# Local attention taken batch by batch with small conditioning matrices, and recurrence biases put into PSUM

## The chip, the core and the metric

One core of one Trainium2 chip runs the whole program. The metric is the device time of one execution in microseconds. The engines are TensorE (PE, with its weight loads shown as PEld), VectorE (DVE), ScalarE (ACT), GpSimd (POOL) and SyncE (SP), and the DMA queues.

## What is computed

A two-layer network on `x` of 8 batches, 256 positions and 128 features, all float32. Only two of its parts bear on this change. The first is local attention with 16 heads of 64 features, in which each position sees one conditioning key and three neighbouring keys:

```python
q = (x @ WQ_w + WQ_b).reshape(Bx, Lx, nh, d)
k = (x @ WK_w + WK_b).reshape(Bx, Lx, nh, d)
ak = (ax @ WK_w + WK_b).reshape(Bx, 1, nh, d)
av = (ax @ WV_w + WV_b).reshape(Bx, 1, nh, d)
k_shift = ...            # keys at t-1, t, t+1, zero beyond the ends
K = concat([ak, k_shift]); V = concat([av, k_shift])
alphas = softmax(einsum('blhd,blhjd->blhj', q, K) / sqrt(d))
att = einsum('blhj,blhjd->blhd', alphas, V)
return att @ WO_w + WO_b
```

The second is a gated recurrence of 256 steps:

```python
r = sigmoid(xr_t + h @ W_hr)         # xr, xz, xn = x @ W + b, with b_ir, b_iz, b_in
z = sigmoid(xz_t + h @ W_hz)
n = tanh(xn_t + r * (h @ W_hn + b_hn))
h_new = (1.0 - z) * n + z * h
```

Between them lies linear attention (and the residual `x + ...`), after them a routed feed-forward layer, and then a second layer with a scan, another attention and a mixture of experts.

## The kernel before

Each engine has its own queue, written out by hand in the order in which it runs; semaphores join them. The stages follow one another, each in a block that all engines leave before the next begins.

**Layout.** `setup` transposes `x` into `xT`, features on partitions, tokens ordered by position and then batch, so that a neighbour in time is 8 columns away.

**`local_attention`.** Tokens come in two halves of 1024, and the 1024 inner features in 8 slices `c` of 128 (two heads), which gives 16 units `u`. Of a unit, PE projects `q` and `k` in pieces of 512 columns plus one of 8 for the edge (L276), ACT keeps them with their biases (L363, L366), and DVE forms four products of 1024 elements: q with the conditioning key (L430) and with three shifts of `k` (L433). The score sums are 32 matmuls (L288): each takes 128 tokens of a product as weights (the stationary operand) and streams `headsel`, 128 columns of which two hold ones, so that all sums of the unit gather in one PSUM tile `sc`, tokens on partitions. DVE then makes the softmax in ten small instructions a unit (L443 to L468), ending in a split of the probabilities into three bf16 parts; PE transposes these (L299) and spreads them over the features with the 0/1 matrix `pick` (L310), eight times a unit, into two PSUM buffers `bc`. DVE multiplies each by values (L478 conditioning, L482 keys), adds four terms (L489, L493), and PE projects the result out (L318) with the sum in `y_ps`. DVE works one unit ahead with the products: its order is products of `u+2`, the last sum of `u-1`, four terms and two more, the softmax of `u+1`, a sum, two terms.

**`linear_attention`** reads `yB` batch by batch, and at its end adds the residual `xT` (L762).

**`gru_scan`.** Per step three matmuls of 8 columns (L898) add `h @ W` to what `inputs` (L867) has put in PSUM for 16 steps: x times three weights, and one matmul with one row (`ones_row`) as the moving operand for the bias b_hn. ACT makes `reset` (sigmoid, L951), `fresh` (sigmoid of the negative, L953) and the first half of `mix` (tanh, L956), each with a bias tile; DVE makes `narg` (L990, waits for `reset`), the second half of `mix` (L993, waits for `fresh`) and the new state `hist` (L997, waits for both). PE fills the rest of a step with matmuls on nothing but `identb` (`fill`, L886): `units` of 128 columns, normally 16, fewer where the step has other work. The four `inputs` of the next group of 16 steps lie in steps 11 to 14 of a group:

```python
for s in range(T):
    pe.wait_ge(state, s + 1)
    ...                                  # three matmuls, r, n, z
    elif g + 1 < GROUPS and 0 <= k - FEED < 4:
        inputs(g + 1, k - FEED)
        units = 12
    fill(units)
```

Of the kernel before, what the change touches and what calls it, by code (L numbers as in the profile page):

```python
# [40 lines left out]
E = 8  # L41
# [8 lines left out]
for _name, _count in (("bq", NC), ("bk", NC), ("bv", NC), ("bo", 1), ("bout", 1), ("alpha", 1),  # L50
                      ("lq1", 1), ("lk1", 1), ("lq2", 1), ("lk2", 1), ("b1", E * NF), ("cond", B),
                      ("router", E), ("gate", E), ("gir", 1), ("giz", 1), ("gin", 1)):
    ROWS[_name] = (_at, _count)
    _at += _count
# [7 lines left out]
def allocate(nc, ctx):  # L62
# [12 lines left out]
    n.gru_b = sb("gru_b", [1, P])  # L75
# [17 lines left out]
    n.later_loads = 16 * 13  # L93
# [3 lines left out]
def setup(nc, n, a, wq, wk, wv, wo):  # L97
# [4 lines left out]
             ("lq2", a["L1_attn_lambda_q2"]), ("lk2", a["L1_attn_lambda_k2"]),  # L102
             ("gir", a["L0_cond2_b_ir"]), ("giz", a["L0_cond2_b_iz"]), ("gin", a["L0_cond2_b_in"])]
    with ExitStack() as local:
# [9 lines left out]
        with nc.Block() as block:  # L114
# [13 lines left out]
            def _(act):  # L128
# [41 lines left out]
def local_attention(nc, n, a, yB, wq, wk, wv, wo, wqkv, wout):  # L170

    HALF = TOK // 2
    HB = HALF // P
    SH = B
    KW = HALF + 2 * SH
    UNITS = 2 * NC
    J = 4
    with ExitStack() as local:
        def sb(name, shape, dt=F32):
            return local.enter_context(nc.sbuf_tensor(name, shape, dt))  # L180

# [4 lines left out]

        headsel = sb("headsel", [P, 2 * P])
        pick = sb("pick", [24, J, 2, HD], BF16)  # L190
        akT, avT = sb("akT", [P, NC, B]), sb("avT", [P, NC, B])
        qb = [sb(f"qb{i}", [P, HALF]) for i in range(4)]
        kb = [sb(f"kb{i}", [P, KW + SH]) for i in range(4)]
        prod = [sb(f"prod{i}", [P, J, HALF]) for i in range(2)]
        s_max, s_sum, s_rec = (sb(k, [P, HB * 2]) for k in ("s_max", "s_sum", "s_rec"))
        s_sh, s_exp, prob, rest1, rest2 = (sb(k, [P, HB * 2, J]) for k in ("s_sh", "s_exp", "prob", "rest1", "rest2"))
        parts = [sb(f"parts{i}", [P, HB, 3, 2 * J], BF16) for i in range(2)]
        probT = [sb(f"probT{i}", [24, HALF], BF16) for i in range(2)]
        term = [sb(f"term{i}", [P, J, 512]) for i in range(2)]
        pair = [sb(f"pair{i}", [P, 2, 512]) for i in range(2)]  # L200
        att = [sb(f"att{i}", [P, 512]) for i in range(2)]
        y_ps = [local.enter_context(nc.psum_tensor(f"y_ps{i}", [P, 512], F32)) for i in range(2)]
        pj = [local.enter_context(nc.psum_tensor(f"pj{i}", [P, 512], F32)) for i in range(2)]
        bc = [local.enter_context(nc.psum_tensor(f"bc{i}", [P, 512], F32)) for i in range(2)]
        sc = local.enter_context(nc.psum_tensor("sc", [P, P // (2 * J), J, 2], F32))
        tr = local.enter_context(nc.psum_tensor("tr", [24, HALF], BF16))

        const_a = sem("const_a"); const_done = sem("const_done")
        cond_proj = sem("cond_proj"); cond_kept = sem("cond_kept")
        proj_done = sem("proj_done"); proj_kept = sem("proj_kept")  # L210
        prod_v = sem("prod_v")
        score_done = sem("score_done"); soft = sem("soft"); exp_done = sem("exp_done")
        parts_done = sem("parts_done"); turned = sem("turned"); turned_kept = sem("turned_kept")
# [4 lines left out]
        def pieces(u):  # L218
            h, c = divmod(u, NC)
            t0 = h * HALF  # L220
            k0 = 0 if h == 0 else t0 - SH
            return ([("q", t0, 0, 512), ("q", t0 + 512, 512, 512)]
                    + [("k", k0, SH, 512), ("k", k0 + 512, SH + 512, 512), ("k", k0 + 1024, SH + 1024, SH)])


        def key(u, j, at, width):
            base = (u // NC) * SH + (j - 1) * SH + at
            return kb[u % 4][:, base:base + width]

        with nc.Block() as block:  # L230

            @block.sync
            def _(sp):
# [5 lines left out]
                sp.dma_start(n.gru_b[:, :], a["L0_cond2_b_hn"].rearrange("(r d) -> r d", r=1)).then_inc(n.load_later, 16)  # L239
# [6 lines left out]
            def _(pool):  # L246
                pool.memset(pick[:, :, :, :], 0.0).then_inc(const_a, 1)
                for part in range(3):
                    pool.wait_ge(const_a, part + 1)
                    pool.affine_select(out=pick[:, :, :, :], in_=pick[:, :, :, :], compare_op=ALU.not_equal, fill=1.0,  # L250
                                       base=-8 * part, pattern=[[-1, J], [-J, 2], [0, HD]],
                                       channel_multiplier=1).then_inc(const_a, 1)

            @block.tensor
            def _(pe):
# [7 lines left out]
                pe.wait_ge(cond_kept, 2)  # L263
                pe.wait_ge(const_done, 2)
                pe.wait_ge(const_a, 4)

                def project(u, i):
                    if u >= UNITS:
                        return
                    c = u % NC  # L270
# [2075 lines left out]
```

## Time and profile before

| | |
|---|---|
| median of 3 runs | 1704.32 us (1698.82 to 1705.1) |
| profiled execution, its own time | 1703.82 us |
| its span | 1702.1 us |
| mean granted clock of TensorE | 0.931 of full |
| busy: PE, PEld, DVE, ACT, POOL | 91%, 65%, 45%, 37%, 8% |

How to read it: the span runs from the first to the last instruction, and the execution's own time is 1.7 us longer. A busy share is an average over stages that have different limits, and the fill matmuls count as busy PE; what a stage costs is read from its own stretch. The granted clock is 1.0 at 2.4 GHz and 0.5 at 1.2 GHz. An engine's idle time matters only where another engine does not set the pace.

### The profile page before, as it was taken

Reading aid. Unit: us, or ns where it says so; the run is one execution under the profiler, and the core shown is the slowest. Engines: PE = TensorE matmul, PEld = TensorE weight load, DVE = VectorE, ACT = ScalarE, POOL = GpSimd, SP = SyncE. Lnnn points to the kernel's source line nnn. Section 1 sums busy time; section 2 is a strip of 40 time slices with the busy share of each in tenths; the row PEclk is TensorE's granted clock in tenths of the full one; section 3 lists DMA queues with packets and bytes.
Section 4 is the critical chain, followed back from the end, with each engine's and each line's share of the span. In section 5 each row is a group of like instructions: output and inputs, shape, how many; then the busy total and the mean of one; then the engine's idle time right before and its main releaser. Section 6 shows DMA issues by size and latency. Waiting matters only on the chain. (4 is left out here: it accounts for less than half of the span.)

```text
span 1702.1 us, 28619 instructions
## 1 busy us (share of the span) xinstructions
PE 1544.6 (91%) x10754; PEld 1104.7 (65%) x10754; DVE 759.0 (45%) x2445; ACT 635.5 (37%) x2046; POOL 129.7 (8%) x179
## 2 busy tenths in 40 slices
PE   7999989879999899999999986769999999866995
PEld 5666655537777666666666662558888888654663
DVE  2777668755445333333333327123333333565223
ACT  3211212135555344444444430214344444523442
POOL 0000000000000000000000001530000000003662
PEclk9989889889999999999999975879999999966998
DMA  4000000000000300000000000120000000001113
GB/s 146 1 1 1 0 1 1 1 0 1 1 1 1 112 6 7 6 6 6 6 6 6 7 6 4 34 73 21 21 26 20 27 14 2 1 1 45 44 42 92
DMA packets 35905, 33.81 MB, mean 20 GB/s; under 512 B 3548, under 2 KB 29624, under 8 KB 35640
## 3 DMA queue, kind: packets, MB, share of 16 engines
q1 hardware_dynamic: 27816, 20.37, 4.0%
q0 software_dynamic: 3840, 7.41, 1.4%
q10 hardware_dynamic: 4112, 4.19, 0.8%
q8 instruction: 87, 1.43, 0.4%
q14 instruction: 50, 0.41, 0.1%
HBM read 24.07 MB, written 7.90 MB: 19 GB/s over the span
## 5 line engine op out<-in xcount | busy, mean ns | idle before, releaser
L886 PE MATMUL gspare<-identb 128*128 128x512 bf16 x829 | 220.4, 378 | 0.0
L1567 PE MATMUL spare<-identb 128*128 128x128 bf16 x3166 | 218.2, 219 | 0.0
L1567 PEld LDWEIGHTS spare<-identb 128*128 128x128 bf16 x3166 | 201.8, 103 | 4.3
L288 PE MATMUL sc<-headsel,prod 128*128 128x128 f32 x1024 | 162.0, 311 | 0.7 <-DVE prod L433 0.7
L288 PEld LDWEIGHTS sc<-headsel,prod 128*128 128x128 f32 x1024 | 140.2, 215 | 26.2 <-issue 23.9
L898 PEld LDWEIGHTS pre_r<-hist,gru_w 128*128 128x128 f32 x512 | 77.0, 188 | 97.4 <-DVE hist L997 96.5
L990 DVE TENSOR_TENSOR_SCAN narg<-reset,pre_n 128x16 f32<-128x16 f32 x256 | 47.8, 187 | 199.6 <-ACT reset L951 199.6
L951 ACT ACTIVATE reset<-pre_r,cols 128x8 f32<-128x8 f32 x256 | 68.6, 268 | 182.5 <-PE pre_r L898 182.5
L1618 DVE TENSOR_TENSOR_SCAN targ<-gates,pairs 128x16 f32<-128x16 f32 x256 | 49.1, 192 | 140.6 <-ACT gates L1577 140.6
L886 PEld LDWEIGHTS gspare<-identb 128*128 128x128 bf16 x829 | 81.9, 110 | 41.2
L1537 PEld LDWEIGHTS s_pre<-s,wT 128*128 128x128 f32 x512 | 77.0, 190 | 40.8 <-ACT s L1580 40.2
L1537 PE MATMUL s_pre<-s,wT 128*128 128x8 f32 x512 | 98.0, 264 | 2.0 <-ACT s L1580 0.4
L898 PE MATMUL pre_r<-hist,gru_w 128*128 128x8 f32 x512 | 97.9, 263 | 1.4 <-DVE hist L997 1.2
L898 PE MATMUL pre_z<-hist,gru_w 128*128 128x8 f32 x512 | 94.1, 256 | 0.0
L898 PE MATMUL pre_n<-hist,gru_w 128*128 128x8 f32 x512 | 94.1, 256 | 0.0
L1615 DVE TENSOR_SCALAR pairs<-s,leak 128x8 f32<-128x8 f32 x256 | 59.5, 232 | 70.7 <-ACT s L1580 70.5
L1577 ACT ACTIVATE gates<-s_pre 128x8 f32<-128x8 f32 x256 | 45.5, 178 | 107.8 <-PE s_pre L1537 107.8
L953 ACT ACTIVATE fresh<-pre_z,g_minus 128x8 f32<-128x8 f32 x256 | 68.6, 268 | 45.7 <-PE pre_z L898 45.6
L1580 ACT ACTIVATE s<-targ 128x8 f32<-128x8 f32 x256 | 53.4, 209 | 84.3 <-DVE targ L1618 84.3
L482 DVE TENSOR_TENSOR term<-bc,kb 128x512 f32<-128x512 f32 x96 | 63.2, 686 | 33.3 <-PE bc L310 33.2
L898 PEld LDWEIGHTS pre_n<-hist,gru_w 128*128 128x128 f32 x512 | 77.7, 192 | 0.0
L898 PEld LDWEIGHTS pre_z<-hist,gru_w 128*128 128x128 f32 x512 | 77.7, 192 | 0.0
(386 smaller groups left out, 2531.4 us busy)
## 6 DMA issues: line engine op xcount, KB each, us to landing
w<-in_L_ffn_W SPq DMA_DIRECT2D x1, 2048.0 KB, 10.3
raw<-in_L_ffn_wg SPq DMA_DIRECT2D x8, 256.0 KB, 2.9
raw<-in_L_ffn_wu SPq DMA_DIRECT2D x8, 256.0 KB, 2.7
raw<-in_L_ffn_wd SPq DMA_DIRECT2D x8, 256.0 KB, 2.6
wqkv<-in_L_attn_Wqkv SPq DMA_DIRECT2D x1, 1536.0 KB, 6.3
hrow<-htok SPq DMA_DIRECT2D x16, 64.0 KB, 1.5
frow<-ytok SPq DMA_DIRECT2D x16, 64.0 KB, 1.5
f_back<-frow SPq DMA_DIRECT2D x4, 256.0 KB, 3.3
```

The costliest lines, as they stand in the source:

```text
L288: mm = nc.tensor.matmul(sc[:, :, :, :].rearrange("p i j h -> p (i j h)"), prod[u % 2][:, j, P * i:P * i + P], headsel[:, P - 2 * k:2 * P - ...
L482: nc.vector.tensor_tensor(term[s % 2][:, j, :], bc[g % 2][:, :], key(u, j, 512 * m, 512), ALU.mult).then_inc(term_done, 1)
L886: nc.tensor.matmul(spare[:, :, :], n.identb[:, :], n.identb[:, :].unsqueeze(1).broadcast_to([P, 4, P]), start=True, stop=True)
L898: nc.tensor.matmul(out, n.gru_w[:, i, :], h, start=False, stop=True, skip_group_check=True).then_inc(ready, 1)
L951: nc.scalar.activation(second(reset[s % 2][:, :]), gate_slot(pre_r, s), ACT.Sigmoid, bias=bir).then_inc(r_done, 1)
L953: nc.scalar.activation(second(fresh[s % 2][:, :]), gate_slot(pre_z, s), ACT.Sigmoid, bias=minus[:, 0:1], scale=-1.0).then_inc(z_done, 1)
L990: V.tensor_tensor_scan(narg[p][:, :], reset[p][:, :], n_slot(s), 0.0, ALU.mult, ALU.add).then_inc(narg_done, 1)
L1537: nc.tensor.matmul(pre[s // G % 2][:, at:at + B], wT[:, 0, :], s2[:, 8 * s:8 * s + B], start=False, stop=True, skip_group_check=True).then ...
L1567: nc.tensor.matmul(spare[:, 0:P], n.identb[:, :], n.identb[:, :], start=True, stop=True)
L1580: nc.scalar.activation(s2[:, 8 * s + 8:8 * s + 16], second(targ[s % 2][:, :]), ACT.Tanh).then_inc(state, 1)
L1615: nc.vector.tensor_scalar(second(pair), s2[:, 8 * s:8 * s + 8], leak[:, 0:1], None, ALU.mult).then_inc(leaked, 1)
L1618: nc.vector.tensor_tensor_scan(targ[s % 2][:, :], gates[s % 2][:, :], pair, 0.0, ALU.mult, ALU.add).then_inc(arg_done, 1)
```

## The change

Local attention goes through four groups `g` of two batches (512 tokens, `xB` ordered by batch and then position), and within a group through the eight slices, so there are 32 steps `s` and a neighbour in time is one column away. The keys of a step lie in a ring `kb` with a zero at either end of each batch.

- The conditioning key needs no product: `akZ` and the transposed `WQ` give a matrix `gq` per batch, which `cond_scores` multiplies with `x` once a group; the bias is `gcol`. The conditioning value needs no term: `WO` times `avZ` gives `av_wo`, which takes the probabilities `p0T` straight into `y_ps`. These matrices are made in steps 1 to 4.
- Scores have `headsel` as weights (64 columns) and the product as the moving operand (512 columns), three matmuls a step, into one tile `sc` of 64 rows for all heads of the group.
- The softmax runs once a group instead of once a unit; `turn_scores` brings the scores to tokens on partitions first. The terms of a step follow ten steps (`LAG`) behind its scores, so the loop has 43 rounds.
- In the recurrence b_ir, b_iz and b_in are three more one-row matmuls of `inputs`, with `start=False`; the two sigmoids and the tanh lose their bias tile. The one-row matmuls lie two to a step in steps 14 and 15, with 8 units of fill. Before the first step stand 12 fill matmuls (`WARM`).
- The residual is read from `xB`; three small loads move from `setup` to the later loads.

```diff
-                    out = n.xT[:, :].rearrange("p (i t b) -> p b i t", i=2, b=B)[:, 2 * g:2 * g + 2]
-                    nc.scalar.activation(out, turn[g % 2][:, :, :].rearrange("p (b i) t -> p b i t", i=2),
+                    nc.scalar.activation(n.xB[:, 512 * g:512 * g + 512], turn[g % 2][:, :, :].rearrange("p i t -> p (i t)"),
...
-                    for j in range(J):
-                        k = J * i + j
-                        mm = nc.tensor.matmul(sc[:, :, :, :].rearrange("p i j h -> p (i j h)"),
-                                              prod[u % 2][:, j, P * i:P * i + P], headsel[:, P - 2 * k:2 * P - 2 * k],
-                                              start=(k == 0), stop=(k == HB * J - 1))
+                def scores(s, j):
+                    if j == 0 and c == 0 and g >= 1:
+                        pe.wait_ge(sc_kept, GB * g)
+                    pe.wait_ge(prod_v, J * s + j + 1)
+                    r = row(c, j)
+                    mm = nc.tensor.matmul(sc[:, :], headsel[:, R - r:2 * R - r], prod[s % 2][:, j, :],
+                                          start=(c == 0 and j == 0), stop=False)
+                def cond_scores(g):
+                    for i in range(GB):
+                        b = GB * g + i
+                        mm = nc.tensor.matmul(sc[:, T * i:T * i + T], gq[:, b, :], n.xB[:, T * b:T * b + T],
+                                              start=False, stop=(i == GB - 1))
+                for s in range(STEPS + LAG + 1):
+                    u = s - LAG
+                    project(s + 2, 0)
+                    spread_probs(u, 0)
+                    project(s + 2, 1)
+                    spread_probs(u, 1)
+                    project_out(u - 1)
...
+                    if s % NC == 0 and 1 <= s // NC <= NG:
+                        turn_scores(s // NC - 1)
+                    scores(s, 0)
+                    spread_probs(u, 2)
+                    scores(s, 1)
+                    scores(s, 2)
+                    if s % NC == NC - 1 and s < STEPS:
+                        cond_scores(s // NC)
+                    if s % NC == 1 and 1 <= s // NC <= NG:
+                        turn_probs(s // NC - 1)
...
+                def product(s, j):
+                    if j == 0:
+                        dve.wait_ge(proj_kept, 2 * (s + 1))
+                        if s >= 2:
+                            dve.wait_ge(score_done, s - 1)
+                    nc.vector.tensor_tensor(prod[s % 2][:, j, :].rearrange("p (b t) -> p b t", b=GB),
+                                            qb[s % 3][:, :].rearrange("p (b t) -> p b t", b=GB),
+                                            kb[:, s % NK, :, j:j + T], ALU.mult).then_inc(prod_v, 1)
...
+                def weighted(u, j):
+                    dve.wait_ge(spread, k + 1)
+                    nc.vector.tensor_tensor(term[u % 2][:, j, :].rearrange("p (b t) -> p b t", b=GB),
+                                            bc[k % 2][:, :].rearrange("p (b t) -> p b t", b=GB),
+                                            kb[:, u % NK, :, j:j + T], ALU.mult).then_inc(term_done, 1)
...
-                    lhsT, rhs = n.gru_b[:, :], n.ones_row[:, :]
-                    nc.tensor.matmul(out, lhsT, rhs, start=True, stop=False, skip_group_check=True)
+                        lhsT, rhs = n.gru_b[:, i - 3, :], n.ones_row[:, :]
+                    nc.tensor.matmul(out, lhsT, rhs, start=(i < 3), stop=False, skip_group_check=True)
...
+                fill(4 * WARM)
+                pe.wait_ge(n.load_later, n.later_loads)
+                pe.wait_ge(const, 1)
...
-                    nc.scalar.activation(second(reset[s % 2][:, :]), gate_slot(pre_r, s), ACT.Sigmoid, bias=bir).then_inc(r_done, 1)
+                    nc.scalar.activation(second(reset[s % 2][:, :]), gate_slot(pre_r, s), ACT.Sigmoid).then_inc(r_done, 1)
                     nc.scalar.activation(second(fresh[s % 2][:, :]), gate_slot(pre_z, s), ACT.Sigmoid,
-                                         bias=minus[:, 0:1], scale=-1.0).then_inc(z_done, 1)
+                                         scale=-1.0).then_inc(z_done, 1)
                     nc.scalar.activation(first(mix[s % 2][:, :]), second(narg[s % 2][:, :]), ACT.Tanh,
-                                         bias=minus[:, 1:2], scale=-1.0).then_inc(n_done, 1)
+                                         scale=-1.0).then_inc(n_done, 1)
```

**Where PE's order moves in local attention.** One unit of 1024 tokens before, from the transposes of one unit to the first scores of the next but one; the rows name line, operation and tiles:

```order
L299 MATMUL tr<-identb,parts 24x128 x8
L288 MATMUL sc<-headsel,prod 128x128 x8
L310 MATMUL bc<-probT,pick 128x512
L288 MATMUL sc<-headsel,prod 128x128 x4
...
L310 MATMUL bc<-probT,pick 128x512
L276 MATMUL pj<-xT,wq 128x512
L310 MATMUL bc<-probT,pick 128x512
L276 MATMUL pj<-xT,wq 128x512
L318 MATMUL y_ps<-att,wo 128x512
L276 MATMUL pj<-xT,wk 128x512 x2
L276 MATMUL pj<-xT,wk 128x8
```

And one step of 512 tokens now, in the middle of the loop:

```order
L284 MATMUL pj<-xB,wq 128x512
L380 MATMUL bc<-probT,pick 128x512
L284 MATMUL pj<-xB,wk 128x512
L380 MATMUL bc<-probT,pick 128x512
L397 MATMUL y_ps<-att,wo 128x512
L332 MATMUL sc<-prod,headsel 64x512
L380 MATMUL bc<-probT,pick 128x512
L332 MATMUL sc<-prod,headsel 64x512 x2
```

The 32 narrow score matmuls of a unit have become six wide ones of two steps, and the eight spreads six.

**Where PE's order moves in the recurrence.** The end of a group before, steps 14 and 15, from the last recurrent matmul of step 14:

```order
L898 MATMUL pre_z<-hist,gru_w 128x8
L867 MATMUL pre_n<-ones_row,gru_b 128x128
L886 MATMUL gspare<-identb 128x512 x3
L898 MATMUL pre_r<-hist,gru_w 128x8
L898 MATMUL pre_n<-hist,gru_w 128x8
L898 MATMUL pre_z<-hist,gru_w 128x8
L886 MATMUL gspare<-identb 128x512 x4
```

The same place now:

```order
L1078 MATMUL pre_z<-hist,gru_w 128x8
L1044 MATMUL pre_n<-ones_row,gru_b 128x128
L1044 MATMUL pre_r<-ones_row,gru_b 128x128
L1063 MATMUL gspare<-identb 128x512 x2
...
L1078 MATMUL pre_z<-hist,gru_w 128x8
L1044 MATMUL pre_z<-ones_row,gru_b 128x128
L1044 MATMUL pre_n<-ones_row,gru_b 128x128
L1063 MATMUL gspare<-identb 128x512 x2
```

One one-row matmul with three fills behind it, and four fills in the next step, have become two one-row matmuls and two fills in either step.

## Rows read from the trace of the kernel before

**Rows 1.** Busy time of each engine in two stretches: local attention, recurrence (us, engine busy (instructions), clock, DMA).

```profile
20.90:368.10 347.20, 312.08 (x1504) 196.60 (x1504) 248.97 (x416) 70.78 (x116) 0.00 (x0) 0.91 0.01 3
...
566.20:1002.00 435.80, 433.82 (x2789) 292.26 (x2789) 143.18 (x790) 204.74 (x844) 0.00 (x0) 1.00 0.05 16
```

**Rows 2.** Groups of instructions by line and shape, stretch of local attention.

```profile
L288 PE MATMUL sc<-headsel,prod 128*128 128x128 f32 x1024 | 162.0, 311 | 0.7 <-DVE prod L433 0.7
...
L433 DVE TENSOR_TENSOR prod<-qb,kb 128x1024 f32<-128x1024 f32 x48 | 55.8, 1220 | 0.0
...
L452 DVE TENSOR_TENSOR prob<-s_exp,s_rec 128x64 f32<-128x64 f32 x16 | 3.6, 225 | 0.6
```

**Rows 3.** Timeline of PE in local attention (start us, length us, engine, line, instruction, count [idle before]).

```profile
68.00 0.39 PE L310 MATMUL bc<-probT,pick 24*128 24x512 bf16 x1 [1.74 <-DVE term L478]
...
74.09 1.16 PE L288 MATMUL sc<-headsel,prod 128*128 128x128 f32 x8
75.18 0.38 PE L310 MATMUL bc<-probT,pick 24*128 24x512 bf16 x1
75.49 1.12 PE L276 MATMUL pj<-xT,wq 128*128 128x512 f32 x2
76.55 0.38 PE L310 MATMUL bc<-probT,pick 24*128 24x512 bf16 x1
76.87 1.12 PE L276 MATMUL pj<-xT,wq 128*128 128x512 f32 x2
77.83 1.02 PE L318 MATMUL y_ps<-att,wo 128*128 128x512 f32 x2
78.69 2.19 PE L276 MATMUL pj<-xT,wk 128*128 128x512 f32 x6
```

**Rows 4.** Busy time and granted clock around that wait, 2 us each.

```profile
66.00:68.00 2.00, 0.27 (x3) 0.07 (x1) 1.97 (x4) 0.00 (x0) 0.00 (x0) 1.00 0.00 0
...
70.00:72.00 2.00, 2.00 (x9) 1.55 (x9) 0.69 (x1) 0.00 (x0) 0.00 (x0) 0.50 0.00 0
```

**Rows 5.** Timeline of DVE in local attention.

```profile
67.86 1.28 DVE L482 TENSOR_TENSOR term<-bc,kb 128x512 f32<-128x512 f32 x2
```

**Rows 6.** Timeline of PE at the end of linear attention.

```profile
561.54 3.72 PE L630 MATMUL out_ps<-l_headsT,wout 128*128 128x256 f32 x16 [0.69 <-ACT l_headsT L691]
```

**Rows 7.** Timeline of ACT and DVE in one step of the recurrence.

```profile
715.66 0.27 ACT L951 ACTIVATE reset<-pre_r,cols 128x8 f32<-128x8 f32 x1 [0.52 <-PE pre_r L898]
...
715.96 0.19 DVE L990 TENSOR_TENSOR_SCAN narg<-reset,pre_n 128x16 f32<-128x16 f32 x1 [0.78 <-ACT reset L951]
716.11 0.27 ACT L953 ACTIVATE fresh<-pre_z,g_minus 128x8 f32<-128x8 f32 x1 [0.18 <-PE pre_z L898]
716.27 0.29 ACT L956 ACTIVATE mix<-narg,g_minus 128x8 f32<-128x8 f32 x1
716.41 0.17 DVE L993 SCALAR_TENSOR_TENSOR mix<-fresh,hist 128x8 f32<-128x8 f32 x1 [0.26 <-ACT fresh L953]
...
716.66 0.19 DVE L997 TENSOR_TENSOR_SCAN hist<-fresh,mix 128x16 f32<-128x16 f32 x1
...
717.34 0.27 ACT L951 ACTIVATE reset<-pre_r,cols 128x8 f32<-128x8 f32 x1 [0.52 <-PE pre_r L898]
```

**Rows 8.** Timeline of a step with the bias matmul among the fill.

```profile
700.17 0.27 ACT L951 ACTIVATE reset<-pre_r,cols 128x8 f32<-128x8 f32 x1 [0.77 <-PE pre_r L898]
...
700.51 0.48 PE L867 MATMUL pre_n<-ones_row,gru_b 1*128 1x128 f32 x2
...
700.93 0.82 PE L886 MATMUL gspare<-identb 128*128 128x512 bf16 x3
...
701.91 0.27 ACT L951 ACTIVATE reset<-pre_r,cols 128x8 f32<-128x8 f32 x1 [0.83 <-PE pre_r L898]
```

**Rows 9.** Timeline of the second scan, whose sigmoid has no bias tile.

```profile
1250.00 0.18 ACT L1577 ACTIVATE gates<-s_pre 128x8 f32<-128x8 f32 x1 [0.48 <-PE s_pre L1537]
1250.28 0.19 DVE L1618 TENSOR_TENSOR_SCAN targ<-gates,pairs 128x16 f32<-128x16 f32 x1 [0.49 <-ACT gates L1577]
```

More of the change, by code:

```diff
@@ L196, in local_attention @@
[L196 to L206, printed above, removed]
+        akZ, avZ = sb("akZ", [P, NC, B, 2]), sb("avZ", [P, NC, B, 2])
+        wqT = sb("wqT", [P, NC, P])
+        gq = sb("gq", [P, B, R])
+        grow = sb("grow", [1, B, R])
@@ L226, in key, with row @@
[L226 to L228 removed]
+        n.early_sems = range(n.load_linear.num + 1, y_kept.num + 1)
+        def row(c, j):
+            return 32 * (c // 4) + 8 * (j + 1) + 2 * (c % 4)
         with nc.Block() as block:
@@ L246, in _ @@
             def _(pool):
[L247 to L252, printed above, removed]
+                pool.memset(pick[:, :, :, :, :], 0.0).then_inc(const_a, 1)
+                done = 1
+                for j in range(J):
+                    for part in range(3):
+                        pool.wait_ge(const_a, done)
+                        pool.affine_select(out=pick[:, j, :, :, :], in_=pick[:, j, :, :, :], compare_op=ALU.not_equal,
+                                           fill=1.0, base=-HR * part - 8 * j, pattern=[[-2, 4], [-1, 2], [0, HD]],
+                                           channel_multiplier=1).then_inc(const_a, 1)
+                        done += 1
             @block.tensor
@@ new lines, in spread_probs @@
+                def spread_probs(u, j):
+                    if not 0 <= u < STEPS:
+                        return
+                    g, c = divmod(u, NC)
+                    k = J * u + j
+                    if j == 0 and c == 0:
+                        pe.wait_ge(turned_kept, g + 1)
+                    if k == 0:
+                        pe.wait_ge(const_a, 10)
+                        pe.wait_ge(av_kept, 2)
+                    if k >= 2:
+                        pe.wait_ge(term_done, k - 1)
+                    nc.tensor.matmul(bc[k % 2][:, :], pick[:, j, c % 4, :, :].rearrange("r h d -> r (h d)"),
+                                     probT[:, c // 4, :], start=True, stop=True).then_inc(spread, 1)
@@ new lines, in keep_scores @@
+                def keep_scores(g):
+                    act.wait_ge(group_scored, g + 1)
+                    if g == 0:
+                        act.wait_ge(gcol_kept, 1)
+                    else:
+                        act.wait_ge(sc_turned, g)
+                    for i in range(GB):
+                        b = GB * g + i
+                        nc.scalar.activation(sc_sb[:, T * i:T * i + T], sc[:, T * i:T * i + T], ACT.Identity,
+                                             bias=gcol[:, b:b + 1]).then_inc(sc_kept, 1)
@@ new lines, in _ @@
+                for j in range(J):
+                    product(0, j)
+                for s in range(STEPS + LAG + 1):
+                    u = s - LAG
+                    after, at = divmod(s, NC)
+                    g = after - 1 if 1 <= after <= NG else None
+                    split = g is not None and at == 1
+                    product(s + 1, 0)
+                    if split:
+                        soft_sum(g)
+                    attended(u - 1)
+                    if split:
+                        soft_reciprocal(g)
+                    weighted(u, 0)
+                    if split:
+                        soft_scale(g)
+                    product(s + 1, 1)
+                    if split:
+                        part_high(g)
+                    weighted(u, 1)
+                    if split:
+                        part_rest(g)
+                        part_middle(g)
+                    product(s + 1, 2)
+                    if split:
+                        part_last(g)
+                        part_low(g)
+                    if s == 1:
+                        keep_cond_products()
+                    if s == 2:
+                        keep_cond_keys()
+                    if s == 3:
+                        keep_cond_bias()
+                    if g is not None and at == 0:
+                        soft_max(g)
+                    weighted(u, 2)
+                    if g is not None and at == 0:
+                        soft_shift(g)
+                    pair_terms(u)
```

549 lines of the change are left out of this document (307 added, 242 removed).

## The prediction

> **What bounds the kernel now.** I cut the trace into stages by the table of busy time per stretch, and read the two stretches that the change touches. Local attention takes 347.2 us, with PE busy for 312 and DVE for 249 and a mean granted clock of 0.91; the recurrence takes 435.8 us with PE busy throughout [rows 1]. The reader is to see that the first is near a PE limit, and that the second's full PE says nothing, since fill matmuls make it.
>
> In local attention the groups of instructions show where PE goes: the narrow score matmuls alone are busy for 162 us in 1024 records, two for each of the 512 matmuls [rows 2]. The timeline gives real prices, from one start to the next. Four of them and the spread behind them take 1.40 us (74.09 to 75.49), so four take 1.09 and one 0.27; a bf16 spread of 512 columns takes 0.32 (75.18 to 75.49); a float32 matmul of 512 columns takes 1.06 with a spread behind it (75.49 to 76.55), and 0.96 or 0.86 with another float32 one behind it [rows 3]. Once a unit PE also waits, 1.74 us before 68.00, for a term that DVE makes only after its four long products [rows 3]; and after that idle time the granted clock reads 0.50, that is 1.2 GHz, where it was 1.00 before it [rows 4]. So a unit pays for its wait twice.
>
> In the recurrence I read the timeline of one step, since nothing overlaps from step to step. The period is 1.68 us (715.66 to 717.34). `reset` starts; `fresh` can start only 0.45 later, when PE has its third matmul done; `mix` on DVE starts 0.03 after `fresh` ends; `hist` starts 0.25 after `mix` [rows 7].
>
> **Local attention, priced.** I go through PE's order, since DVE has less: eight instructions of 512 elements a step. Two such take 1.28 [rows 5], so a step is 8 x 0.64 = 5.1 us.
> - A middle step has six wide float32 matmuls, three with a spread behind them (1.06) and three not (0.93, between 0.86 and 0.96), and three spreads (0.32): 3.18 + 2.79 + 0.96 = 6.93 us. Rounds 10 to 29 are of this kind: 138.6.
> - Rounds 0 to 9 have no terms, five float32 matmuls at 0.93: 4.65 each, 46.5. Rounds 30 and 31 lack the two projections: 4.8 each, 9.6.
> - Rounds 32 to 42 have terms alone. PE needs about 2 us; DVE needs five instructions, 3.2, and the third term waits for a spread that stands behind the projection out, which waits for the sum: 0.69 + 1.06 + 0.4 + 0.64 + 0.64 is 3.4. At the low clock the same loop takes 4.8. I take 4.0, as PE is half idle there: 44.
> - Before the loop four projections, two at the low clock as the engine comes from a wait: 5.4.
> - The conditioning matrices: 48 small float32 matmuls and transposes (8 + 16 + 8 + 8 + 8) at 0.27: 13. None is hidden, as PE sets the pace.
> - Per group: four matmuls of 256 columns, 0.46 each by eight such in 3.72 [rows 6], that is 1.9; eight float32 transposes at 0.27, 2.2; eight bf16 ones, 0.5: 4.6, times four 18.4.
> - Waits. DVE has eleven more instructions in the round after a group. One of 64 elements is 0.225 and one of 1024 is 1.22 [rows 2], so 192 to 256 elements come to 0.35 to 0.42, about 4 us in all. That puts the round at 9 us against 6.9 + 1.5 on PE. I count 1 us for three groups and 3 for the last, where nothing else covers it: 6. The last copy adds 0.7.
>
> The sum is 282 us, against 347: **65 us less**. What goes is the narrow scores (16 x 32 x 0.27 = 138, for which 96 wide ones at some 0.97 come, 93), a quarter of the spreads, the wait and its slow clock. In the middle rounds no wait of PE remains: `spread` 2 needs the first term, which DVE has two instructions after the round's start, and `product` needs the scores of the round before, which end as the round ends. `setup` copying into `xB` without a stride, and the residual read without one, I cost at nothing: PE waits there for the last weights from DMA and for its own sums.
>
> **The recurrence, priced.** The sigmoid with a bias tile takes 0.27 and the tanh 0.29 [rows 7]; the sigmoid of the second scan, the same size and without one, 0.18 [rows 9]. `fresh` still starts at 0.45; with 0.18 it ends at 0.63, `mix` starts at 0.66 and `hist` at 0.91, against 1.00 now. I take 0.08 a step, 256 steps: 20.5 less. The other end is that the shorter record is not a shorter wait: the second scan's DVE instruction starts 0.28 after its sigmoid starts [rows 9], and the one behind `reset` 0.30 after [rows 7], which is 0.02 a step, 5 us. I take the first, since the trace has both waits and these two scans differ in what else their DVE waits for.
>
> The Trainium skill, "ScalarE: Activation LUTs", section "What ACT_TABLE_LOAD costs", has each pointer operand of [128,1] add about 93 ns to an activation. By that rule the term is 20 us or a little more; by the start-to-start rows alone it would be 5. The durations in the trace agree with the rule, and whether the wait does is what the runs must show.
>
> Against it stand PE's steps 14 and 15. A one-row matmul occupies 0.42 (700.51 to 700.93) and its step already took 1.74 (700.17 to 701.91), so PE bounded it [rows 8]. A second one in place of a fill (0.82 for three, with a tail, so 0.2 and more) makes 1.94, in two steps of a group that would like 1.60: 0.68, less the 0.06 lost now, 15 times: 9 us. The 12 fills before the first step and three more one-row matmuls there are 2.5 + 1.3 us, part of it beside the wait for the constants: 3. The net is **8.5 us less**, between 20 less and 7 more.
>
> **The sum.** 1703.8 - 65 - 8.5 = 1630 us. The profiled execution and the median of 1704.3 are the same within half a microsecond, so 1630 stands for both.
>
> **The rivals.**
> - **The clock swings.** The Trainium skill, "TensorE: Matmul & The Clock Gate", section "A second HAM failure mode: psum-queue depth-cycling", tells of a kernel whose short idle times between groups of matmuls made the rate go up and down. As a mechanism here: each middle step keeps several waits of some tenths on DVE or ACT, and the mean clock stays at the 0.91 of now. The other 0.09 as half-rate time adds to 276 us of PE work some 0.09 x 276 = 25: 1655. Against it is that PE has more to do per step than DVE. 0.12.
> - **DVE becomes the bound.** Six of its eight instructions now read three-dimensional tiles whose rows of 256 start at odd columns. If those cost double, DVE needs 9 us a step against 6.9: 20 x 2 and 11 x 1.3, 55 more, 1685. Against it: the products of now read `kb` at shifted columns too, and run at 1.22 for 1024 elements [rows 2]. 0.06.
> - **Slower than before.** DVE's extra time makes PE wait in every round, as it waits now before 68.00, but 32 times and not 16, and the clock stays at 1.2 GHz through the stage. Then the work of 276 us is some 540 and the kernel ends near 1890. It decides when the share at the low clock passes (65 + 8.5)/276, 27%. For it speaks that the wait of 1.74 did halve the clock [rows 3, 4]. 0.03.
> - **The bias tiles were worth nothing.** Then the recurrence loses 7 instead of gaining 8.5: 1645. It lies inside the forecast's range. That the tiles are in fact gone is seen in the order. 0.14.
>
> **How the numbers follow.** The forecast with its own spread (1605 to 1645) has 0.60, the missing bias gain 0.14, the swinging clock 0.12, DVE as the bound 0.06, slower 0.03, and 0.05 is left for a gain beyond 1605, with the tail at 3.4 us a round, small matmuls at 0.2 and the full 20 us in the recurrence. The range, 1600 to 1662, leaves out most of the last three. Half a per cent, 8.5 us, is what a measurement here tells from no change; all cases but the slower one and a sliver of DVE's lie below it: faster 0.95, same 0.02, slower 0.03.
>
> **What would show it.** Local attention's stretch should be near 282 us at a clock of 0.97 or more, middle rounds 6.9 us apart, and PE waiting under 0.3 us in them. The narrow scores should be replaced by wide ones at 0.9 to 1.06 from start to start. In the recurrence the period should be 1.60, and 1.9 in steps 14 and 15, with `reset` at 0.18. It is wrong if the clock is below 0.9 in the middle rounds, if DVE's instructions on `kb` take over 0.75, or if the period stays at 1.66.

## The result, and the profile after

The changed kernel takes 1898.93 us (median of 10, 1869.48 to 1918.45); the kernel before, beside it, 1704.76 us (median of 10). The ratio is 1.103, with a 95% interval from 1.096 to 1.110: **slower**, where 1630 us was forecast. The profiled execution of the changed kernel took 1898.3 us, with a span of 1896.5. The ratio compares the faster executions of either kernel: it leaves out three of the kernel before, at 2008 to 2017 us, and the seven of the changed kernel at 1897 us and more.

The page of the changed kernel, its span and the rows of PE and of its granted clock in 40 slices of 47 us:

```profile
span 1896.5 us, 26934 instructions
...
PE   7999979999999999999999999766999999976995
...
PEclk8999959999965555555555555568899999995998
```

PE is as busy as before, and its clock stands at 0.5 in 14 slices in the middle of the run. The busy time by stretches says which stage that is (columns as in [rows 1]: us, PE, PEld, DVE, ACT, POOL busy, then clock and DMA):

```profile
20.90:285.00 264.10, 246.10 (x656) 84.27 (x654) 176.12 (x317) 58.72 (x92) 0.00 (x0) 0.90 0.01 2
285.00:484.90 199.90, 192.59 (x1024) 143.60 (x1025) 97.46 (x242) 107.83 (x193) 0.00 (x0) 0.98 0.00 1
484.90:539.60 54.70, 54.54 (x370) 38.98 (x371) 17.84 (x102) 17.30 (x102) 0.00 (x0) 1.00 0.29 90
539.60:1197.00 657.40, 657.40 (x2472) 495.89 (x2471) 125.05 (x686) 121.14 (x742) 0.00 (x0) 0.50 0.01 3
```

Local attention takes 264.1 us, against 347.2 [rows 1]: 83 us less, more than forecast. Linear attention follows with 199.9. The recurrence starts at a clock of 1.00 for 54.7 us, and then runs 657.4 us at 0.50. From the first new state to the last one is 430 us before and 706 now: 276 us more. The sum by stages: 83.1 less in local attention, 1.8 more in linear attention (199.9 against 198.1), 276.3 more in the recurrence (712.1 against 435.8) and 0.6 less behind it make the 194.4 between the spans.

**Local attention.** The PE timeline of one middle round (start us, length us, then engine, line and instruction):

```profile
102.75 1.12 PE L284 MATMUL pj<-xB,wq 128*128 128x512 f32 x2
103.72 0.38 PE L380 MATMUL bc<-probT,pick 72*128 72x512 bf16 x1
103.94 1.02 PE L284 MATMUL pj<-xB,wk 128*128 128x512 f32 x2
104.80 0.38 PE L380 MATMUL bc<-probT,pick 72*128 72x512 bf16 x1
105.02 1.02 PE L397 MATMUL y_ps<-att,wo 128*128 128x512 f32 x2
105.97 1.07 PE L332 MATMUL sc<-prod,headsel 128*64 128x512 f32 x2
106.97 0.39 PE L380 MATMUL bc<-probT,pick 72*128 72x512 bf16 x1
107.29 1.93 PE L332 MATMUL sc<-prod,headsel 128*64 128x512 f32 x4
109.15 1.12 PE L284 MATMUL pj<-xB,wq 128*128 128x512 f32 x2
```

The round takes 6.40 us (102.75 to 109.15), with no wait of PE in it. The float32 matmuls go at 0.86 to 1.00, where 0.86 to 1.06 was priced. The spreads don't all go as priced: two of the three take 0.22 (103.72 to 103.94, 104.80 to 105.02), where they took 0.32 in [rows 3]. The pick matrix now has 72 rows and had 24. The third, with its 72 rows, still takes 0.32 (106.97 to 107.29), so the number of rows alone does not explain it, and no run tried it.

The last eleven rounds, which hold terms only:

```profile
253.38 2.08 PE L397 MATMUL y_ps<-att,wo 128*128 128x512 f32 x2 [0.77 <-DVE att L645]
255.25 1.06 PE L380 MATMUL bc<-probT,pick 72*128 72x512 bf16 x2
256.67 0.61 PE L380 MATMUL bc<-probT,pick 72*128 72x512 bf16 x1 [0.36 <-DVE term L627]
258.05 2.08 PE L397 MATMUL y_ps<-att,wo 128*128 128x512 f32 x2 [0.77 <-DVE att L645]
```

A round takes 4.67 us (253.38 to 258.05), and PE waits in it for the sum and for the first term. From 230.6 to 285.0 the granted clock is 0.55 in the mean; from 60 to 230.6 it is 1.00.

**The recurrence while the clock held.** ACT and DVE in one step, which answers to [rows 7]:

```profile
519.72 0.18 ACT L1133 ACTIVATE reset<-pre_r 128x8 f32<-128x8 f32 x1 [0.83 <-PE pre_r L1078]
...
520.01 0.19 DVE L1169 TENSOR_TENSOR_SCAN narg<-reset,pre_n 128x16 f32<-128x16 f32 x1 [0.80 <-PE pre_n L1078]
520.17 0.18 ACT L1135 ACTIVATE fresh<-pre_z 128x8 f32<-128x8 f32 x1 [0.27 <-PE pre_z L1078]
520.24 0.20 ACT L1138 ACTIVATE mix<-narg 128x8 f32<-128x8 f32 x1
520.38 0.17 DVE L1172 SCALAR_TENSOR_TENSOR mix<-fresh,hist 128x8 f32<-128x8 f32 x1 [0.18 <-ACT fresh L1135]
...
520.58 0.19 DVE L1176 TENSOR_TENSOR_SCAN hist<-fresh,mix 128x16 f32<-128x16 f32 x1
...
521.27 0.18 ACT L1133 ACTIVATE reset<-pre_r 128x8 f32<-128x8 f32 x1 [0.83 <-PE pre_r L1078]
```

The period is 1.55 us here and 1.53 to 1.54 in most steps. `fresh` still starts 0.45 after `reset`, as forecast. The tanh starts 0.07 after `fresh` and not 0.16, and `hist` stands 0.86 after `reset` where it was 1.00.

**The fall.** PE at the end of the second group of 16 steps, in its last step (counted 15) and the first of the next group:

```profile
538.72 0.48 PE L1044 MATMUL pre_z<-ones_row,gru_b 1*128 1x128 f32 x2
539.05 0.38 PE L1044 MATMUL pre_n<-ones_row,gru_b 1*128 1x128 f32 x2
539.36 0.60 PE L1063 MATMUL gspare<-identb 128*128 128x512 bf16 x2
539.80 0.38 PE L1078 MATMUL pre_r<-hist,gru_w 128*128 128x8 f32 x2
...
540.89 1.87 PE L1063 MATMUL gspare<-identb 128*128 128x512 bf16 x4
542.55 0.43 PE L1078 MATMUL pre_r<-hist,gru_w 128*128 128x8 f32 x2
```

Two one-row matmuls, two fills (0.60), and the next four fills already take 1.87 where four took 1.02. The profile has no idle time of PE anywhere around it (columns as above):

```profile
535.00:540.00 5.00, 5.00 (x36) 4.08 (x36) 1.64 (x9) 1.37 (x9) 0.00 (x0) 0.98 0.02 5
540.00:545.00 5.00, 5.00 (x19) 3.42 (x20) 1.09 (x6) 1.19 (x7) 0.00 (x0) 0.50 0.00 0
```

From then on a step is 2.80 us or more, and PE sets it:

```profile
702.89 0.19 DVE L1176 TENSOR_TENSOR_SCAN hist<-fresh,mix 128x16 f32<-128x16 f32 x1
...
703.95 0.43 PE L1078 MATMUL pre_r<-hist,gru_w 128*128 128x8 f32 x2
```

The new state is ready at 703.08, and PE comes to it at 703.95, 0.87 later, since it is still at the step's other work. So at 1.2 GHz PE is busy without a break, and its clock does not come back before the recurrence ends.

### The profile page after: what moved, and what is told of

It reads as the page before. It is cut to its first block and busy times, and to the rows that moved or that the text cites. A ratio compares the mean times of both kernels' runs of the same rounds, so it can differ in the third digit from the quotient of the medians.

```text
span 1896.5 us, 26934 instructions
## 1 busy us (share of the span) xinstructions
PE 1758.7 (93%) x9969; PEld 1238.4 (65%) x9969; DVE 687.5 (36%) x2335; ACT 557.5 (29%) x2022; POOL 134.9 (7%) x185
## 5 line engine op out<-in xcount | busy, mean ns | idle before, releaser
L1063 PE MATMUL gspare<-identb 128*128 128x512 bf16 x796 | 361.7, 590 | 1.0 <-PEq L748 1.0
L1078 PEld LDWEIGHTS pre_r<-hist,gru_w 128*128 128x128 f32 x512 | 158.7, 317 | 84.9 <-issue 57.0
L1133 ACT ACTIVATE reset<-pre_r 128x8 f32<-128x8 f32 x256 | 46.0, 180 | 412.7 <-PE pre_r L1078 412.7
L1078 PE MATMUL pre_n<-hist,gru_w 128*128 128x8 f32 x512 | 140.4, 348 | 0.0
L1078 PE MATMUL pre_z<-hist,gru_w 128*128 128x8 f32 x512 | 140.4, 348 | 0.0
L1078 PEld LDWEIGHTS pre_n<-hist,gru_w 128*128 128x128 f32 x512 | 132.1, 315 | 0.0
L1078 PEld LDWEIGHTS pre_z<-hist,gru_w 128*128 128x128 f32 x512 | 132.1, 315 | 0.0
L332 PE MATMUL sc<-prod,headsel 128*64 128x512 f32 x192 | 93.9, 606 | 0.0
L1135 ACT ACTIVATE fresh<-pre_z 128x8 f32<-128x8 f32 x256 | 46.0, 180 | 159.4 <-PE pre_z L1078 159.4
L548 DVE TENSOR_TENSOR prod<-qb,kb 128x512 f32<-128x512 f32 x96 | 64.2, 686 | 38.3 <-PE sc L332 33.6
```

The source lines that it names most:

```text
L332: mm = nc.tensor.matmul(sc[:, :], headsel[:, R - r:2 * R - r], prod[s % 2][:, j, :], start=(c == 0 and j == 0), stop=False)
L548: nc.vector.tensor_tensor(prod[s % 2][:, j, :].rearrange("p (b t) -> p b t", b=GB), qb[s % 3][:, :].rearrange("p (b t) -> p b t", b=GB), k ...
L1063: nc.tensor.matmul(spare[:, :, :], n.identb[:, :], n.identb[:, :].unsqueeze(1).broadcast_to([P, 4, P]), start=True, stop=True)
L1078: nc.tensor.matmul(out, n.gru_w[:, i, :], h, start=False, stop=True, skip_group_check=True).then_inc(ready, 1)
```

## The experiments

All ran as whole kernels, with the kernel before beside them. Steps of a group are counted from 0 to 15, and a "pair" is the two one-row bias matmuls of step 14 or 15. The theories carry letters that go on through the section. What is called the one-a-step kernel is the third.

**1. One part of the change at a time: local attention.** The changed kernel with the recurrence of before, its bias loads and its bias tiles.

> Local attention of the change, recurrence of before. Theory A (the two steps of a group that hold two one-row matmuls and only two fills let TensorE's clock fall, and a step bounded by PE does not get it back): local attention ends some 84 us earlier, the recurrence keeps its 1.68 us a step at a clock of 1.0, 1620 us. Theory B (the clock falls because the stages ahead end at another time or leave the engine in another state): the recurrence falls here too, 2.8 us a step, about 1900 us.

Measured: 1619.37 us (1618.63 to 1621.04), ratio 0.951 (0.948 to 0.953). The local part alone is worth 85 us, and the recurrence keeps its clock behind it. Theory B is out.

**2. The other part alone: the recurrence.** The kernel before with `gru_scan` of the change and its four bias loads.

> Local attention of before, recurrence of the change. Theory A: the clock falls at step 14 or 15 of one of the first groups, 2.8 us a step from there, about 1980 us. Theory B: the recurrence holds its clock, 1.53 us a step, about 1675 us.

Measured: 1989.68 us (1977.33 to 2003.0), ratio 1.165. The steps of its profiled execution are 1.53 us for 14 steps, 1.74 in steps 14 and 15, 2.37 in the next and then 2.80 to 3.20. The clock falls with this part alone, and right behind the first two pairs.

**3. The one-row matmuls apart.**

```diff
-    TURN, HID, RELU, OUT, FEED = 1, 2, 4, 8, 11
+    TURN, HID, RELU, OUT, FEEDS = 1, 2, 4, 8, (5, 6, 7, 10, 11, 12, 13)
...
-                    elif g + 1 < GROUPS and 0 <= k - FEED < 3:
-                        inputs(g + 1, k - FEED)
+                    elif g + 1 < GROUPS and k in FEEDS:
+                        inputs(g + 1, FEEDS.index(k))
                         units = 12
-                    elif g + 1 < GROUPS and 3 <= k - FEED < 5:
-                        inputs(g + 1, 2 * (k - FEED) - 3)
-                        inputs(g + 1, 2 * (k - FEED) - 2)
-                        units = 8
```

> The change with its seven inputs one to a step (steps 5, 6, 7, 10 to 13), 12 units of fill beside each. Theory A (two in a step with 8 units are what lets the clock fall): it holds, 1.53 us a step and 1.7 where a one-row matmul lies, recurrence about 403 us, in all about 1600 us. Theory C (the one-row matmuls or the shorter step as such let it fall, wherever they lie): falls again, about 1890 us.

Measured: 1598.19 us (1597.44 to 1599.08), ratio 0.938 (0.936 to 0.941). The same work in another order is 300 us faster. Steps with a one-row matmul take 1.73, the others 1.53. The number of fills is the same in both orders. Theory C in its plain form is out: neither the shorter step nor the number of one-row matmuls brings the clock down in these runs.

**4. More fill beside the pair.** The changed kernel with `units = 12` in steps 14 and 15 in place of 8.

> The change with 12 units of fill, not 8, in steps 14 and 15, which still hold two one-row matmuls each. If it is the little fill of these two steps (theory A in its plain form): it holds, each of the 30 steps 0.43 us longer, about 1617 us. If it is the two one-row matmuls in a row, whatever stands behind them: falls, about 1890 us.

Measured: 1911.68 us (1908.47 to 1912.36). The clock falls, in the last step of the second group as in the changed kernel. More fill in these steps does not help. That speaks against the plain form of A, little fill.

**5. The same pair on 128 rows.** `gru_b` and `ones_row` get 128 partitions, `gru_b` zeros below its first row; numbers and places are the same, and `units` is 8.

```diff
-    n.gru_b = sb("gru_b", [1, 4, P])
-    n.ones_row = sb("ones_row", [1, P])
+    n.gru_b = sb("gru_b", [P, 4, P])
+    n.ones_row = sb("ones_row", [P, P])
...
+                pool.memset(n.gru_b[:, :, :], 0.0)
```

> The change, two bias matmuls in steps 14 and 15 with 8 units, but each on 128 rows (127 of them zero weights) in place of one. Theory A1 (the clock falls because the engine does too little in a row: three narrow recurrent matmuls, two bias matmuls, only then fill; how many rows the bias matmul has does not count): falls, about 1890 us. Theory A2 (a one-row matmul counts as next to nothing, a full one as work): holds, and each is 0.2 to 0.3 us cheaper, about 1590 to 1600 us.

Measured: 1587.68 us (two runs, 1585.11 and 1590.25), ratio 0.931. The clock holds in both, with two bias matmuls in a row and 8 units. PE in step 14:

```profile
512.64 0.37 PE L1079 MATMUL pre_z<-hist,gru_w 128*128 128x8 f32 x2
512.87 0.47 PE L1045 MATMUL pre_n<-ones_row,gru_b 128*128 128x128 f32 x2
513.17 0.39 PE L1045 MATMUL pre_r<-ones_row,gru_b 128*128 128x128 f32 x2
513.39 0.59 PE L1064 MATMUL gspare<-identb 128*128 128x512 bf16 x2
513.83 0.28 PE L1079 MATMUL pre_r<-hist,gru_w 128*128 128x8 f32 x2
```

The two bias matmuls start 0.30 and 0.22 before what follows them, 0.52 together, and the step is 1.54 us as any other. In the change they took 0.64 (538.72 to 539.36) and the step 1.74. So the 127 rows of zeros are not only free, they are faster, if by some 0.1 us a matmul and not by the 0.2 to 0.3 that I expected. Theory A1 is out. A2 stands in so far as the rows decide; that the clock counts rows is not shown by it, as the change of rows between two matmuls goes with them.

**6. One fill between the two.** In steps 14 and 15: one-row matmul, one fill, one-row matmul, one fill.

> The change, steps 14 and 15 with the same two one-row matmuls and the same two fills, but one fill between the two. If it is the stretch without fill that counts (A1): that stretch is 0.4 us shorter, as in the one-a-step kernel, and the clock holds, 1600 us. If it is the amount of fill in these steps: falls, 1890 us.

Measured: 1935.08 us (two runs, 1934.39 and 1935.76). The clock falls, behind the first two pairs. It is not the length of the stretch without fill either. Splitting made the step dearer, 2.04 against 1.74: in its timeline a fill takes 0.32 ahead of a one-row matmul (512.61 to 512.93) and 0.23 ahead of a full one (513.34 to 513.57), and a one-row matmul 0.42 ahead of a fill.

**7. Half the fill beside full rows.** As experiment 5, with 4 units in steps 14 and 15.

> Two 128-row bias matmuls in steps 14 and 15 and only 4 units of fill there, not 8. Theory A2: it holds, about 1588 us, though these steps have half the fill of the change's. If it was the little work of any kind in these steps, and full rows only helped by being a little more of it: falls, about 1890 us.

Measured: 1589.44 us (1582.7 to 1590.18). The clock holds, with half the fill that the changed kernel has in these steps. The step is no shorter for it (1.53 against 1.55): the fill takes 0.31 from start to start and the matmul behind it 0.25, against 0.22 and 0.14 in experiment 5, so some 0.2 us are slack, though the profile shows PE busy. Two steps with little fill did no harm here when the bias matmuls used all rows, and with one row the same place lost the clock with twice the fill, and with three times (experiment 4).

**8. Can the clock come back?**

```diff
+                    if g >= 1 and k == TURN + 3:
+                        units = 80
                     fill(units)
```

> The change with 80 units of fill, not 16, in step 4 of each group but the first. Theory: the recurrence stays at 1.2 GHz because nothing in a step is dense enough to bring the clock back; a burst is. It then comes back in step 4, falls again at the next pair, about 36 us a group in place of 45: about 1770 us. If the clock were held down for another reason (a limit over a long time), the bursts only add 15 times 6.9 us: about 2000 us.

Measured: 1710.48 us (1707.91 to 1737.05, eight runs), ratio 1.005: no better than the kernel before. In the profiled execution the clock falls at 8 of the 15 ends of a group, and it is back in each of the eight bursts that follow. So the pairs of a group do not bring it down each time; without bursts one fall is enough. PE in such a step 4:

```profile
554.74 0.43 PE L1078 MATMUL pre_r<-hist,gru_w 128*128 128x8 f32 x2
...
555.88 6.82 PE L1063 MATMUL gspare<-identb 128*128 128x512 bf16 x20
562.54 0.28 PE L1078 MATMUL pre_r<-hist,gru_w 128*128 128x8 f32 x2
...
563.13 1.02 PE L1063 MATMUL gspare<-identb 128*128 128x512 bf16 x4
```

Twenty fills take 6.7 us here, 0.33 each in the mean: the first at 0.43, the last at 0.22. Behind them the recurrent matmuls are at full rate again, and four fills take 1.02. So nothing holds the clock down over a long time in these runs. In the changed kernel the ordinary steps, with PE busy from end to end, did not bring it up in 657 us, and here 20 fills in a row did. The forecast of 1770 took every pair to fall.

**9. What a bias tile costs, first try.** The one-a-step kernel with a tile of zeros as the bias of both sigmoids and of the tanh.

> The one-a-step kernel with a tile of zeros as the bias of both sigmoids and the tanh: the same numbers, the bias tile back in the instruction. It prices the bias tile by itself. If a step of 1.53 us owes its gain to the tiles: back to 1.68 us, 256 x 0.15 = 38 us more than without it, less where the one-row matmuls bound the step, 1630 us. If the shorter sigmoids are only a shorter record (the prediction's other end, 0.02 a step): 1603 us.

Measured: 1685.23, 1690.73, 1941.2 and 1942.46 us, median 1815.96, no interval, where 1630 or 1603 was expected. The clock fell in all four, by their mean granted clocks (0.892, 0.893, 0.757 and 0.754, against 0.929 to 0.936 in experiment 3); in the profiled one after 203 steps, in the second of four steps in a row with a one-row matmul each. The steps before that are 1.67 to 1.68, as before the change, and 1.73 with a one-row matmul. So one one-row matmul a step is not safe, and the time of this kernel is no price. From the one-a-step kernel, which held in four of four, it differs by the tiles alone, which make the steps 0.15 us longer at the same work of PE: this suggests that how dense PE's work is matters beside the rows, and does not show it.

**10. The same with the clock held.** Experiment 5 with the tile of zeros.

> The change with 128-row bias matmuls (which held its clock at 1587.7 us) and a tile of zeros as the bias of both sigmoids and the tanh. It prices the bias tile with the clock held. From the steps of the one-a-step kernel with a zero tile, 1.67 to 1.68 us against 1.53: 256 x 0.14 = 36 us more, 1624 us. By the prediction's 0.08 a step: 1608 us.

Measured: 1623.92 us (1619.25 to 1626.6), against 1587.68: 36 us for three bias tiles in 256 steps, 0.14 us a step. The clock held in all four runs (0.928 to 0.935), with the steps as long as in experiment 9: here too the rows part the cases. Its groups of activations:

```profile
L1141 ACT ACTIVATE mix<-narg,cols 128x8 f32<-128x8 f32 x256 | 75.1, 294 | 0.8 <-DVE narg L1172 0.5
L1138 ACT ACTIVATE fresh<-pre_z,cols 128x8 f32<-128x8 f32 x256 | 69.2, 271 | 45.1 <-PE pre_z L1079 45.0
L1136 ACT ACTIVATE reset<-pre_r,cols 128x8 f32<-128x8 f32 x256 | 69.2, 270 | 182.4 <-PE pre_r L1079 182.4
```

The same three without a tile are 180, 180 and 203 ns in the changed kernel.

**11. Fill in the last rounds of local attention.** The one-a-step kernel, with fill matmuls into the free buffer `pj` in rounds 32 to 42.

```diff
+                    if s >= STEPS:
+                        keep_warm(3)
                     project_out(u - 1)
...
                     spread_probs(u, 2)
+                    if s >= STEPS:
+                        keep_warm(2 if s != STEPS + 1 else 8)
```

> The one-a-step kernel with fill matmuls in the last eleven rounds of local attention, three before each projection out and two after the third spread, more in the two rounds of the last softmax. Theory: these rounds run at 1.2 GHz, 4.67 us each, because PE is half idle, and DVE waits 1.40 us in each for a spread behind the projection out; at 2.4 GHz a round is 3.4 to 3.6 us: 12 to 16 us less, about 1584 us. Rival: the fill delays the spreads by as much as it gives, no change from 1598 us.

Measured: 1583.21 to 1589.45 us in four runs of six, by their median 12 under the one-a-step kernel; and 1937.58 and 1939.28 in two. In the profiled one of these the clock falls in the second step of the recurrence, behind the four one-row matmuls that stand in a row ahead of the first step. The tail is faster; the recurrence can lose its clock as in experiment 9.

**12. Both together.** Full rows (experiment 5) and the fill of experiment 11.

> The change with 128-row bias matmuls in the recurrence, at its start too, and with the fill in the last rounds of local attention. Theory A2 (one-row matmuls count as next to nothing): no run falls, 1587.7 less the 15 us of the tail, about 1573 us in every run. If the occasional falls (two of six runs of the kernel with tail fill) had nothing to do with one-row matmuls, some runs come at about 1930 us again.

Measured: 1573.88 us (1570.68 to 1577.55, five runs), ratio 0.924 (0.922 to 0.927). The clock fell in none, and so in none of the 14 executions of the four kernels with full rows (5, 7, 10 and this one), against 6 of 14 with a one-row matmul in each of four steps of a group (3, 9, 11) and every execution with pairs. One round of its tail:

```profile
250.55 1.13 PE L403 MATMUL y_ps<-att,wo 128*128 128x512 f32 x2 [0.34 <-DVE att L659]
251.51 0.38 PE L381 MATMUL bc<-probT,pick 72*128 72x512 bf16 x1
251.73 0.59 PE L386 MATMUL pj<-identb 128*128 128x512 bf16 x2
252.17 0.90 PE L381 MATMUL bc<-probT,pick 72*128 72x512 bf16 x2
252.91 0.81 PE L386 MATMUL pj<-identb 128*128 128x512 bf16 x3
254.06 1.12 PE L403 MATMUL y_ps<-att,wo 128*128 128x512 f32 x2 [0.34 <-DVE att L659]
```

3.51 us (250.55 to 254.06) in place of 4.67, at a clock of 1.0. This version beats both kernels, by 7.6% the one before.

## Why the prediction was wrong

**The step that failed** is the one in "The recurrence, priced" that gave PE's steps 14 and 15 their cost: "in two steps of a group that would like 1.60: 0.68, less the 0.06 lost now, 15 times: 9 us". It priced the pair by the time that it occupies and took the clock of 1.00 in the recurrence as given, because [rows 1] show 1.00 there and PE busy throughout. The runs put in its place: a pair of one-row matmuls in each of two steps brings TensorE to 1.2 GHz, in the profiled executions in the first or second group (the change, experiments 2, 4, 6) and at 8 of 15 places in experiment 8, the same pair on 128 rows does not (5, 7, 10, 12), and once down the recurrence stays down, most steps 1.27 to 1.46 us dearer (2.80 or 2.99 against 1.53), because its ordinary steps did not lift it again. That is 276 us more in the recurrence, where 8.5 less was forecast. With the bias matmuls on full rows and the clock held (experiment 5) the change takes 1587.68 us, so the rest of the sum was off too, by 42 us the other way. I had the clock among the rivals twice, but both times in local attention and both times through PE waiting. That a PE without any idle time could lose its clock stood nowhere.

The sentence on "fill matmuls make it" was nearer than I took it: if the full PE of the recurrence is made by fill, then what takes the place of fill in a step has to be asked whether it holds the clock as well.

**Local attention: right, and undersized.** Forecast 282 us, measured 264. The parts, from the timelines: up to the first round 6.5 us (forecast 5.4); rounds 0 to 9 with the conditioning matrices and one softmax 56.2 (about 64); rounds 10 to 31 147.8 (about 165); the rest 54 (about 49). The middle is 6.40 a round and not 6.93: 0.20 of it by the spreads at 0.22, 0.33 by the six float32 matmuls, which take 5.64 and not 5.97. The small matmuls of the conditioning stage take 0.13 to 0.32, not 0.27 each. The tail is the one part dearer than forecast: 4.67 us a round, near the 4.8 that I had for the low clock, and not 4.0. So the stage's mean clock is 0.90, below the 0.97 that I gave as the sign, through its first 39 us (0.95) and its tail (0.55); in the middle rounds it is 1.00, and the rival of the swinging clock, which had it in every round, is out. DVE did not become the bound: products and terms on `kb` with odd starts are at 0.69, as all 512-element instructions before.

**The bias tiles: right in kind, worth more.** I took 0.08 a step and had 0.02 as the other end; 0.14 was measured (experiment 10). `mix` on DVE starts 0.21 after `fresh` and not 0.30, which I had; but I kept 0.25 from `mix` to `hist`, and it is 0.20. My reading: in the kernel before, `hist` waited for the tanh (over at 716.56, `hist` at 716.66), which started late because ACT was still at `fresh`, and was long itself. Both shrink without a tile. The rival "the bias tiles were worth nothing" is out. On this term the rule of the Trainium skill ("ScalarE: Activation LUTs", section "What ACT_TABLE_LOAD costs", about 93 ns for a pointer operand) agrees with the trace, 270 against 180 ns. It says there too that activations back to back overlap by about 93 ns; the trace is near it, as the tanh starts 0.11 before `fresh` ends, with the tiles and without. So a `fresh` that is 0.09 shorter lets the tanh start 0.09 earlier, 0.07 behind it where 0.16 was.

**Steps 14 and 15 at full clock** take 1.74, not 1.94: the two together 0.42 over two others, six us over 15 groups, where I had nine.

**The range and the chances** had 0.03 for slower, by a lost clock too, but in local attention and through waits. A chance for a lost clock should have been given to each stage whose PE work the change touches. The three runs shown of the kernel before gave no sign that its own time can rise by 300 us.

**What stays open.** Why one-row matmuls bring the clock down was not shown, only that one row and 128 rows part the cases; nothing between was tried. At a change between one row and 128 a matmul also takes 0.08 to 0.10 us longer from start to start, and that time is not told apart from the rows; some 0.2 us of slack beside full rows did no harm (experiment 7). Nor is it known why some pairs in experiment 8 did nothing.

The kernel before took 2008 to 2024 us in 7 of its 46 executions. Where their mean granted clock is on record it is 0.752 to 0.756, against 0.93 in the others, so a lost clock is what they have. Where it falls can be estimated from the changed kernel's steps, 2.94 us in the mean at the low clock against 1.68 in the kernel before: 304 to 320 us more are some 240 to 255 of the 256 steps. So it falls near the start of the recurrence, and not at any of the later steps 14, which hold the same one-row matmul. At the start stand a wait of PE of 1.51 us and a one-row matmul ahead of the first step; which of them it is was not tried, and experiment 1, with the same recurrence, held in four of four.

## What to carry to other kernels

A serial stage that is held at 2.4 GHz by fill matmuls has two speeds, and a small edit can move it to the slow one for good: before putting work in the place of fill, ask whether it uses all rows of the array, and pad a one-row bias matmul with zeros to 128 rows, which here held the clock and was faster as well (1587.68 us against 1898.93). A burst of fill brings a fallen clock back, but it is the dearer remedy: with one in each group the kernel took 1710.48. And run such a kernel ten times before and after, since a single execution can miss what happens in three of ten.

## What was not expected of the hardware

- TensorE's clock fell from 2.4 to 1.2 GHz with PE busy in every stretch around it, in the last of four steps with two one-row matmuls each (14 and 15 of two groups), and stayed there for 657 us of continuous matmuls.
- Twenty fill matmuls in a row brought it back each of the eight times that it had fallen (experiment 8).
- A matmul on one row costs extra at the change from and to full rows: two bias matmuls take 0.64 on one row and 0.52 on 128, and their steps 1.74 and 1.54.
- The bias tile costs an activation 0.09 us, and a step with three of them 0.14 us: more than one tile, and less than the 0.18 of the two that by my reading lie on its path.
